# Second attention: the keys' correction by a constant product on TensorE, and a new order of the round

## The edit

VectorE's `sum_k`, `product0a` and `product0b` go. TensorE multiplies the transposed keys by a constant matrix, 2 on the diagonal less 1 within each head, into columns 384 to 511 of bank 4 (`twice_less_sum`), and VectorE multiplies that by the keys in one operation (`product0`). TensorE's state update now comes behind mixing, and behind it the routing sums (once per sequence, in bank 7 instead of bank 4), the new product and the projection, all ahead of the flips. ScalarE copies the sums, the projection and x1 right behind z, ahead of the logits, the root of the heads and the queries.

```diff
--- before.py
+++ after.py
@@ -43,7 +43,8 @@
 C_PAD = C_TOKEN + TOKENS // P
 JOBS = (ROUTED, ROUTED + SHARED)
 C_OWN = C_PAD + ROWS // P
-NC_COLS = C_OWN + 4
+C_TWICE = C_OWN + 4
+NC_COLS = C_TWICE + 128
 
 
 R_QKV0, R_O0, R_QKV1, R_GATE = 0, 384, 512, 896
@@ -124,7 +125,6 @@
         recs = sb("recs", [P, 3, 2])
         turned = sb("turned", [P, 2, 2 * D])
         scaled = sb("scaled", [P, 2, 2 * D])
-        ksum = sb("ksum", [P, 2, H])
         cyclic = sb("cyclic", [P, 2, H, DH + NDIFF - 1])
         keysT = sb("keysT", [P, P])
         queriesT = sb("queriesT", [P, 4, P])
@@ -182,6 +182,8 @@
                      "a1_nat0 a1_nat1 a1_nat2 a1_nat3 "
                      "got0 got1 got2 got3 got4 got5 got6 got7 c_sum c_store").split():
             s(name)
+        S["a1_twice"], S["a1_first"] = s("a0_num"), s("a0_y")
+        BEFORE = T // 2 * SEQS
         for n in range(2):
             for name in "table pads".split():
                 s(f"{name}{n}")
@@ -812,7 +814,7 @@
                     def copy_sums(i, t):
                         if t == T - 1:
                             a.wait_ge(s("a1_sums"), i + 1)
-                            copy(sums_sb[:, :], banks[4][:, 3 * D:3 * D + T * E + E]).then_inc(s("a1_scopy"), 1)
+                            copy(sums_sb[:, :], banks[7][:, 3 * D:3 * D + T * E + E]).then_inc(s("a1_scopy"), 1)
 
                     def features(i, t):
                         need(a, s("a1_ph"), i, t + 1)
@@ -837,14 +839,14 @@
                     stage(2, high)
                     stage(1, squares)
                     stage(0, copy_z)
+                    stage(-8, copy_sums)
+                    stage(5, copy_qkv)
+                    stage(6, copy_x1)
                     stage(-4, copy_logits)
                     stage(-3, copy_x2)
                     stage(4, root_heads)
                     stage(2, copy_q)
                     roots()
-                    stage(6, copy_x1)
-                    stage(5, copy_qkv)
-                    stage(-8, copy_sums)
 
                 def copy_x2(i, t):
                     need(a, s("a1_t4"), i, t + 1)
@@ -1245,9 +1247,6 @@
                         v.tensor_tensor(qk[:, t, :], scaled[:, t % 2, :], turned[:, t % 2, :], ALU.add)\
                             .then_inc(s("a1_rope"), 1)
 
-                    def sum_k(i, t):
-                        v.tensor_reduce(ksum[:, t % 2, :], heads_of(qk[:, t, D:2 * D]), AX.X, ALU.add)
-
                     def products(i, t):
 
                         need(v, s("a1_high"), i, t + 1)
@@ -1259,14 +1258,12 @@
                                         heads_of(qk[:, t, D:2 * D]).unsqueeze(1).broadcast_to([P, NDIFF - 1, H, DH]),
                                         windows, ALU.mult).then_inc(s("a1_prod"), 1)
 
-                    def product0a(i, t):
-                        v.scalar_tensor_tensor(heads_of(prods[t % 4][:, 0, :]), heads_of(qk[:, t, D:2 * D]), 2.0,
-                                               ksum[:, t % 2, :].unsqueeze(2).broadcast_to([P, H, DH]),
-                                               ALU.mult, ALU.subtract)
-
-                    def product0b(i, t):
-                        p0 = prods[t % 4][:, 0, :]
-                        v.tensor_tensor(p0, p0, qk[:, t, D:2 * D], ALU.mult)
+                    def product0(i, t):
+
+                        v.wait_ge(s("a1_twice"), BEFORE + T * i + t + 1)
+                        need(v, s("a1_qv"), i, t + 5)
+                        v.tensor_tensor(prods[t % 4][:, 0, :], banks[4][:, 3 * D:4 * D], qk[:, t, D:2 * D], ALU.mult)\
+                            .then_inc(s("a1_first"), 1)
 
                     def new_state(i, t):
 
@@ -1298,13 +1295,12 @@
                     v.drain()
                     stage(3, newton_heads(1))
                     stage(8, add_expert(1))
-                    stage(2, product0a)
                     inverse()
                     routes(stage, 1)
                     v.drain()
                     stage(3, newton_heads(2))
                     newton_both(0)
-                    stage(2, product0b)
+                    stage(0, product0)
                     routes(stage, 2)
                     v.drain()
                     stage(3, scale_heads)
@@ -1322,7 +1318,6 @@
                     v.drain()
                     stage(4, sum_squares)
                     stage(8, stats1)
-                    stage(3, sum_k)
                     v.drain()
                     stage(-1, stats2)
                     stage(8, moments1)
@@ -1642,7 +1637,10 @@
                         if t == T - 1:
                             return
                         need(pe, s("a1_prod"), i, t + 1)
+                        pe.wait_ge(s("a1_first"), BEFORE + T * i + t + 1)
                         wait_earlier(pe, s("a1_state"), (T - 1) * i + t)
+                        if t == 0:
+                            wait_earlier(pe, s("a1_scopy"), i - 1)
                         for d in range(NDIFF):
                             for g in range(4):
                                 last = pe.matmul(banks[7][32 * g:32 * g + 32, 32 * d:32 * d + 32],
@@ -1651,10 +1649,16 @@
                                                  start=(t == 0 and d == 0), stop=True, skip_group_check=True)
                         last.then_inc(s("a1_st"), 1)
 
+                    def twice_less_sum(i, t):
+
+                        wait_earlier(pe, s("a1_first"), BEFORE + T * i + t)
+                        need(pe, s("a1_qv"), i, t + 4)
+                        pe.matmul(banks[4][:, 3 * D:4 * D], keysT[:, :], K[:, C_TWICE:C_TWICE + D],
+                                  start=True, stop=True).then_inc(s("a1_twice"), 1)
+
                     def qkv(i, t):
                         need(pe, s("a1_xT"), i, t + 1)
                         need(pe, s("a1_qv"), i, t)
-                        wait_earlier(pe, s("a1_scopy"), min((T * i + t - 13) // T, SEQS))
                         pe.matmul(banks[4][:, 0:3 * D], x1T[:, t, :], WA[1][:, 0:3 * D], start=True, stop=True)\
                             .then_inc(s("a1_qkv"), 1)
 
@@ -1689,22 +1693,23 @@
                         pe.transpose(banks[3][:, P:2 * P], qk[:, t, D:2 * D], ident).then_inc(s("a1_plain"), 1)
 
                     stage(1, scores)
+                    stage(0, mix)
                     stage(0, add_state)
-                    stage(0, mix)
+                    stage(-8, sums)
+                    stage(1, twice_less_sum)
+                    stage(5, qkv)
                     stage(2, flip_q)
                     stage(6, flip_x1)
                     stage(-4, gates)
                     stage(-3, flip_x2)
-                    stage(-8, sums)
-                    stage(5, qkv)
                     stage(0, project)
                     stage(2, shifts)
 
                 def sums(i, t):
 
                     if t == T - 1:
-                        need(pe, s("a1_qv"), i, t + 13)
-                        routing_sums(banks[4], 3 * D, s("a1_mask2"), i, s("a1_sums"))
+                        wait_earlier(pe, s("a1_state"), (T - 1) * min(i + 2, SEQS))
+                        routing_sums(banks[7], 3 * D, s("a1_mask2"), i, s("a1_sums"))
 
                 def flip_x2(i, t):
                     need(pe, s("a1_ln2"), i, t + 1)
@@ -1753,7 +1758,7 @@
              rows(np.arange(ROUTED)),
              2.0 * (p[:, None] + P * np.arange(TOKENS // P)),
              2.0 * (TOKENS + p[:, None] + P * np.arange(ROWS // P)),
-             (p[:, None] // DH % 4 == np.arange(4)[None, :]).astype(f)]
+             (p[:, None] // DH % 4 == np.arange(4)[None, :]).astype(f), 2 * eye - same]
     return np.ascontiguousarray(np.concatenate(parts, 1), dtype=f)
```

## The program it belongs to

```python
x = x + L0_attn(layernorm(x)); x = x + L0_ffn(layernorm(x))
# second attention, on layernorm(x):
q = rope(rmsnorm(x @ Wq.T + bq)); k = rope(rmsnorm(x @ Wk.T + bk)); v = x @ Wv.T + bv
scores = einsum('bqhd,bkhd->bhqk', q, k)
pattern = square(scores / 8) * causal
z = einsum('bhqk,bkhd->bqhd', pattern, v)
x = x + (layernorm(x) + z @ Wo.T)
x = x + L1_ffn(layernorm(x))
```

## Baseline

| | |
|---|---|
| median of three runs | 1472.29 us (1469.65 to 1478.29) |
| profiled execution | 1475.28 us, span 1473.5 us |
| busy 700 to 800 us, in the second attention | PE 87.63, DVE 88.67, ACT 80.63, POOL 57.91 us |
| VectorE, mean of one: product0a L1263, sum_k L1249 | 285 ns, 269 ns |
| ScalarE's wait for VectorE ahead of L783, 600 to 1000 us | 24.0 us in 30 waits |
| VectorE's wait for the routing sums, L1381, 600 to 1000 us | 6.0 us in 6 waits |
| granted clock of TensorE, 700 to 800 us | 0.98 |

### One profiled run, no edit

One profiled execution on the slowest core, in us unless ns is written; L12 is line 12 of the kernel. 1 busy time (PEld: TensorE's weight loads), 2 busy tenths in 40 slices (PEclk: granted clock), 3 DMA queues, 4 the chain that ended last, 5 costly groups with the idle time before them and its releaser, 6 DMA issues.

```text
span 1473.5 us, 40659 instructions
## 1 busy us (share of the span) xinstructions
PE 1245.0 (84%) x13472; PEld 1018.1 (69%) x13472; DVE 945.1 (64%) x3875; ACT 749.6 (51%) x2287; POOL 709.1 (48%) x679
## 2 busy tenths in 40 slices
PE   2787787569999938898888988888699999999997
PEld 1565565458899816665655656566489999999986
DVE  6788887534555568888888889887442222222278
ACT  1344343212222338887887878887444444444443
POOL 1034465675666613334555565564652555555400
PEclk9889787699999959999999999999799999999999
DMA  4101111355666410111111111110255777777565
GB/s 137 28 25 35 34 43 41 104 154 160 194 183 185 137 43 15 30 28 36 44 46 44 42 45 46 42 39 28 60 125 155 228 229 231 226 230 224 156 195 166
DMA packets 147654, 155.19 MB, mean 105 GB/s; under 512 B 19719, under 2 KB 120337, under 8 KB 147496
## 3 DMA queue, kind: packets, MB, share of 16 engines
q1 hardware_dynamic: 130088, 119.30, 29.8%
q0 software_dynamic: 17408, 33.87, 6.8%
HBM read 108.47 MB, written 46.70 MB: 105 GB/s over the span
## 4 chain that ended last, share of the span: by engine, by line
PE 41%; DVE 33%; DVEq 10%; issue 8%; ACT 3%; DMA 2%; SPq 2%; POOL 1%; POOLq 0%; ACTq 0%
PE bank L1452 17%; PE bank L1464 14%; DVE WT L1258 2%; PE bank L1436 2%; DVE X L1192 2%; DVE hsum L1219 2%; DVE qk L1230 2%; DVEq L1322 2%; DVE X L1159 1%; PE bank L1501 1%; DVE scaled L1241 1%; DVE xn L967 1%; DVE turned L1238 1%; DVE qk L980 1%; DVE xn L1214 1%
## 5 line engine op out<-in xcount | busy, mean ns | idle before, releaser
L628 POOL DMA_INDIRECT ys<-YT,spot x288 | 283.1, 983 | 229.9 <-DVE YT L1065 151.0
L1452 PE MATMUL bank<-XC,WT 128*128 128x256 f32 x1152 | 277.6, 385 | 2.9 <-DVE XC L1098 2.9
L648 POOL TENSOR_SCALAR_AFFINE_SELECT score<-score 128x2048 f32<-128x2048 f32 x64 | 144.9, 2263 | 225.4 <-DVE xn L1214 167.2
L1452 PEld LDWEIGHTS bank<-XC,WT 128*128 128x128 f32 x1152 | 210.9, 193 | 27.2 <-DVE XC L1098 3.8
L616 POOL DMA_INDIRECT xs<-xn,idx x128 | 123.1, 962 | 173.3 <-DVE idx L357 134.5
L694 ACT ACTIVATE HT<-bank,WT 128x256 f32<-128x256 f32 x288 | 120.7, 470 | 148.0 <-PE bank L1452 146.2
L1065 DVE TENSOR_TENSOR YT<-bank,BT 128x256 f32<-128x256 f32 x144 | 60.5, 420 | 202.9 <-PE bank L1464 202.6
L692 ACT ACTIVATE SG<-bank,WT 128x256 f32<-128x256 f32 x144 | 60.4, 471 | 177.2 <-PE bank L1452 177.2
L1464 PEld LDWEIGHTS bank<-WT,HT 128*128 128x128 f32 x1152 | 139.9, 192 | 3.7
L662 POOL DMA_INDIRECT xs<-xn,idx x128 | 125.3, 979 | 34.0 <-issue 31.8
L1464 PE MATMUL bank<-WT,HT 128*128 128x128 f32 x1152 | 140.2, 275 | 0.0
(11 more groups left out here) (241 smaller groups left out, 2665.8 us busy)
## 6 DMA issues: line engine op xcount, KB each, us to landing
WT<-w_exp SPq DMA_DIRECT2D x72, 514.5 KB, 3.3
XT<-xs SPq DMA_DIRECT2D x144, 130.0 KB, 2.4
WT<-w_exp SPq DMA_DIRECT2D x72, 258.5 KB, 2.7
got<-ys SPq DMA_DIRECT2D x64, 128.0 KB, 2.8
BT<-b_out SPq DMA_DIRECT2D x73, 64.0 KB, 3.5
ys<-YT,spot POOLq DMA_INDIRECT x288
X<-x_in SPq DMA_DIRECT2D x8, 512.0 KB, 4.2
xs<-xn,idx POOLq DMA_INDIRECT x256, 2.4
```

What stands on the lines that cost most here:

```text
L628: g.indirect_dma_start(ys[n], bass.IndirectOffsetOnAxis(spot[m][:, a_:a_ + 1], 0), YT[m][:, a_, :], None, bounds_check=2 * TOKENS - 1, oob ...
L648: g.affine_select(out=all_scores, in_=all_scores, compare_op=ALU.is_ge, fill=0.0, base=0, pattern=[[0, H], [1, P]], channel_multiplier=-1)\
L1452: last = pe.matmul(hp[:, c, :], own[:, P * cc:P * (cc + 1)], XC[u], start=True, stop=True)
```

## Timing with the edit

Slower: a run takes 0.67% more time than it did.

The changed kernel takes 1485.55 us (median of 14 runs, 1479.05 to 1488.72); the kernel before, on the same chips, 1476.37 us (14 runs). The ratio is 1.0067, with a 95% interval of 1.0049 to 1.0085: slower by 0.7%, where 2.3% was forecast (1506 against 1472.29). The profiled execution's span is 1483.7 us.

What follows compares the result with a forecast made beforehand. VectorE was taken to set the pace before, the ring of TensorE and ScalarE after: 8.2 to 8.4 us a round against 7.73, 30 to 42 us more over 64 rounds, routing sums even; 1506 us forecast, range 1475 to 1532.

Steps and rivals of the forecast that it cites:

- its saving is worth about 26 us: Second attention, VectorE: three small operations out, one back, about 0.4 us a round; about 26 us over 64 rounds.
- The ring takes 8.2 to 8.4 us after: Second attention, TensorE and ScalarE waiting for each other, scores to next scores: 8.2 to 8.4 us a round, against 7.73.
- the 1.57 of the lengths that were added up: ScalarE, projection's copies to root of heads: 0.87 us for those copies, about 0.7 for copies of x1, logits and x2.
- A round takes 7.73 us before, so all 64 grow by 0.5 to 0.65: Second attention, one tile's round, keys to keys: 7.73 us before; 0.5 to 0.65 more over 64 rounds, 30 to 42 us.
- The routing sums count as even: Once per sequence: sums now ahead of the projection, but VectorE's waits for them, about 1 us each, shrink; counted as even.
- The other side, a ring under 7.4 us and 1447 us: Second attention: larger overlaps close the ring under 7.4 us, VectorE's saving comes through, 1447 us; chance of faster 0.17.

## Looking back

### Why the direction was right and the size wrong

**The main cause.** The kernel became slower, 1476.37 to 1485.55 us, because the projection was moved ahead of the flips. TensorE and ScalarE walk fixed lists and wait for each other: the scores of a round need the keys and queries that ScalarE copies at the end of the round before. With the projection and its copies ahead of those, this ring takes 8.19 us a round. With the projection alone put back, and all else of the change kept, the kernel took 1439.61 us and a round without routing work 7.21 us: the move costs about 46 us (1485.55 - 1439.61). That the loss against before is only 9 us, where 34 were forecast, is due to one round in each sequence, told below.

**VectorE is the limit before, and its saving is worth about 26 us where it stays the limit: right, a little less.** With the projection in its old place, the kernel took 1462.26 us with VectorE's three operations and 1439.61 with the product on TensorE: 22.65 us. Rounds without routing work gained only 0.23 us by it (7.44 to 7.21), where about 0.4 was forecast for each, and rounds with it 0.4 to 0.7 on the mean, so the total came near by another split than the forecast's. With the projection moved, the same swap went from 1484.38 to 1485.55 us: nothing. VectorE's saved time turns into a wait, 31.7 us for ScalarE's root of the heads between 600 and 1000 us. With the three operations added to VectorE once more, on top of all the changed kernel does, the time rose by only 7 us, to 1492.89, and most rounds stayed at 8.2 us.

**The ring takes 8.2 to 8.4 us after: right, at its lower end.** The starts of the scores lie 8.19 us apart in most rounds. The projection's copies start 4.98 us after the scores (5.0 forecast), and from the root of the heads to the keys' end it is 1.89 us (1.85 forecast). Two other parts were off and made up for each other: from the projection's copies to the root it took 1.07 us instead of the 1.57 of the lengths that were added up, and the 0.25 us from the keys' end to the next scores were not in the sum. With ScalarE's copies alone put back the round was 7.86 us, as the flips that they had hidden then come into the ring. That ScalarE's order counts is plain in the trace: the root of the heads started at 843.31 us, though its input was complete at 841.62. The Trainium skill (PSUM — Partial Sum Buffer, section "Engine vs sequencer instructions") says that the queues of ScalarE, VectorE and GpSimd are strictly first in, first out, and that matmuls stay in program order; for ScalarE this trace agrees, by those 1.69 us.

**A round takes 7.73 us before, so all 64 grow by 0.5 to 0.65: right on the mean for seven rounds in eight, and in part by luck.** The 7.73 us were read from one round. In the sequence shown the rounds ran from 7.44 us to 9.10; without the 9.10 of its first tile their mean was 7.78 us ((63.57 - 9.10) / 7), and after the change the other seven took 8.24 ((64.92 - 7.25) / 7), 0.46 us more. Over five sequences these means are 7.78 and 8.25. The seven did not grow alike: those without routing work rose by about 0.75 us, those that had taken 8.1 or 8.2 us hardly at all.

**The routing sums count as even: wrong, and this is the step that failed.** They are needed in the round of a sequence's first tile, and that round was multiplied with all others. It did not grow by half a microsecond but shrank by 1.85, from 9.10 to 7.25 us. Before, VectorE stood idle for the sums there, 7.0 us in 7 waits, and further on in that round TensorE stood idle more than 2 us for ScalarE; after, VectorE waited 1.0 us in one wait. The other side of that account is small: a round in which TensorE makes the sums ahead of the projection took 8.26 us instead of 8.19. With the sums early, but with the projection in its old place and VectorE's three operations kept, the first tile's round took 8.05 us: about 1.0 of the 1.85 came with that. With the product on TensorE as well it took 7.54, and with the projection moved 7.25; what the last 0.3 us are was not tried. The ring of 8.19 us does not hold this round, as the first tile has no earlier state to mix in. So a sequence of eight rounds grew by 1.35 us (64.92 - 63.57), eight sequences by 10.8, where 11.2 were measured from the first scores to the last; the first and the last sequence differ, so this close agreement is partly chance. Had the first tile's round grown by 0.46 us as the others did, it would have been about 29.

**TensorE's clock was not in the sum.** Before, the round behind the first tile's ran in part at the lower clock in five of six sequences and took 8.0 to 8.8 us, where it took 7.44 at the full clock; after, none did (the numbers are in the last section). These rounds are part of the means above. By their excess over 7.44 us, before lost some 5 us to this, an estimate.

**The other side, a ring under 7.4 us and 1447 us: did not come.** It is what the kernel does with the projection put back, 7.21 us a round and 1439.61 us.

### What to carry to other kernels

Where engines walk fixed lists, look for the ring that each round must close, and put nothing on it that the next round doesn't need: a projection used five rounds later belongs behind the flips and copies that the next scores wait for. When work leaves the engine that sets the pace, ask how much shorter the next ring is; here it was about 0.2 us in rounds without routing work, and the same change lengthened it. And before multiplying one round by their number, count the kinds of rounds apart over a whole period: here one round in eight, in which the limiting engine had stood idle for a sum, took back 1.85 us of the 3.2 that the other seven added.

### What the runs showed of the hardware

VectorE's product of a PSUM operand and an SBUF operand (128x128, fp32) took 284 ns, and the same operation on two SBUF operands 285: in these rows the read of PSUM took no longer. The Trainium skill (VectorE: DVE Perf Modes, section "The perf-mode tier table (the rule you actually need)") lists fp32 tensor_tensor at the plain rate from either memory; these two rows agree.

ScalarE's copy of queries and keys out of the projection's bank took 436 ns on the mean before, in the midst of other work, and 384 after, where it starts out of a wait; what sets the difference was not tried.

TensorE's granted clock fell below full in some rounds of the kernel before. In the round from 747.82 to 756.53 us it was 0.81, so that part of the round ran at the lower of the two levels (1.2 of 2.4 GHz): the scores took 2.09 us and the round 8.71. In the same place one sequence later, from 811.24 to 818.68, it was 1.00, the scores took 1.14 us and the round 7.44.

```profile
747.82 2.09 PE L1616 MATMUL bank<-queriesT,keysT 32*128 32x512 f32 x8 [0.44 <-ACT xnT L769]
...
756.53 1.14 PE L1616 MATMUL bank<-queriesT,keysT 32*128 32x512 f32 x8 [0.43 <-ACT xnT L769]
```

In the round ahead of each, TensorE had waited for ScalarE, 2.18 us ahead of the former and 2.06 ahead of the latter; what made the difference was not tried. In the kernel after, the granted clock was 1.00 from 600 to 1000 us, where it was 0.98 before.
